# A post-norm transformer block on eight cores: inputs on one queue in order of need, products of ones at the start, row maxima of the last quad sent by DMA

## The chip, the cores and the metric

One Trainium2 chip, all eight of its cores, one launch. Core 2b+h computes half h of batch row b, so the cores share nothing during the run; each has its own copy of the weights. The time is the device time in microseconds of the slowest core.

## The reference

A block with attention and a mixture of experts, each followed by a layer norm:

```
x = layernorm(x + attention(x))      # x: 4 x 1024 x 256, 16 heads of 16
x = layernorm(x + ffn(x))
```

Attention is softmax over a sparse mask: with blocks of 128 tokens, a query sees its own block and block 0, and the queries of block 0 see everything. Query, key, value and output projections carry biases. The feed-forward part adds two shared experts (256 to 512 to 256, silu) and 64 routed experts (256 to 64 to 256, silu), each weighted by the softmax of a router, cut to the 8 largest and rescaled. All data is float32.

## The kernel before

Each core has 512 query tokens (half of block 0 and of block 4, and three blocks of its own) and all 1024 key tokens. Products run in float16 pairs: ScalarE writes the high part of a tensor, VectorE the rest (the low part), and TensorE sums high x high, low x high and high x low.

**Start (lines 364 to 400, 450 to 500, 605 to 645).** SyncE issues five input loads in the order of `INPUT_LOADS`: first half of the query/key weights (256 KB), first half of the inputs (512 KB), the second halves of both, then value and output weights (512 KB); behind them the first two of the feed-forward weight groups (`graw`, 1 MB each). ScalarE waits for VectorE to zero `braw`, issues the two bias rows and three small loads (`router_w`, `b2`, `hidden_bias`, the last into `bcol`), and then converts the inputs in their order (`input_high`), the small inputs (it waits for all three of them), and copies the six query/key projections out of PSUM (`qk_high`). VectorE writes the low parts in the same order. GpSimd splits the biases for the products that add them.

**Stacks.** The high and low halves of keys and queries are copied by DMA into `ks` and `qz`, stacked to 96 rows, so that one product gives a full score. SyncE, ScalarE and GpSimd share these transfers; after its share GpSimd splits the first six feed-forward weight groups (lines 437 to 450), and in the course of that issues a load of the next group to the buffer that it has emptied (`load_group`, line 407).

**Attention.** Four quads of heads (NQ = 4) are run in 24 steps, six to a quad. A hand-written ring of PSUM banks (`ring_entries`) interleaves, step by step, the maxima of the scores (12 per quad, products of line 983 or 987, reductions of line 659), the `rows` of maxima, the scores (line 1030), the exponentials (line 511), the value sums (line 1056) and the way back. The maxima of one quad are transposed to 16 rows (line 995), VectorE negates them and splits them into high and low (lines 671 and 673). For quads 0 to 2 SyncE copies these two parts into rows 96 and 97 of `qz` (line 380), where the score product subtracts them; the first score of a quad waits for both transfers. For the last quad the parts go to `last_rows`, and extra products with `row_pick` (line 1043) subtract them in PSUM after the score products, so that nothing waits for a transfer. The maxima of the last quad come after the scores of step 15, three steps ahead of the last quad's first score (step 18). `VALUES_AFTER` says after how many maxima each of the 16 half value projections is issued.

**After attention.** The output projection and the residual, layer norm (`nmr`, line 741, is minus mean times the reciprocal deviation), router and experts: 40 chunks of 128 hidden units on TensorE. GpSimd's split weights serve the first six groups, ScalarE and VectorE split the last four.

Of the kernel before, what the change touches and what calls it, by code (L numbers as in the profile page):

```python
# [7 lines left out]
TB = 128  # L8
# [3 lines left out]
def post_ln_block_kernel(  # L12
# [33 lines left out]
    _, NT, D = out.shape  # L46
# [30 lines left out]
    VALUES_AFTER = [0, 0, 0, 0, 2, 4, 6, 6, 6, 8, 10, 12, 14, 16, 18, 20]  # L77
# [74 lines left out]
    with ctx:  # L152
# [25 lines left out]
        last_rows, row_pick = sb("last_rows", [48, TB], f16), sb("row_pick", [48, 16], f16)  # L178
# [66 lines left out]
        s_rpick = sem("row_pick_ready")  # L245
# [46 lines left out]
        SETUP_DVE = 5  # L292

# [70 lines left out]
        def _(sp):  # L364
            for n, (is_weight, k, cols) in enumerate(INPUT_LOADS):
                dst, src = (wa, w_attn) if is_weight else (xk, x_keys)
                sp.dma_start(dst[:, k, cols], src[:, k, cols]).then_inc(s_in[n], 16)
            for g in range(2):
                sp.dma_start(graw[g][:, :], w_ffn[g, :, :]).then_inc(s_early[g], 16)
# [7 lines left out]
            for q in range(NQ - 1):  # L377
                sp.wait_ge(s_free, ring_index("rows", q) + 1)
                for j, part in enumerate((mrh, mrl[:, :])):
                    sp.dma_start(qz[KROWS + j:KROWS + j + 1, q, :, :, :], part).then_inc(s_row[q], 16)  # L380
# [80 lines left out]
        def _(act):  # L461
# [17 lines left out]
            act.wait_ge(s_bzero, 1)  # L479
            for j in range(2):  # L480
                act.dma_start(braw[64 * j:64 * j + 2, :], bias_rows).then_inc(s_blo, 16)
            act.dma_start(rwraw, router_w).then_inc(s_small, 16)  # L482
            act.dma_start(b2raw, b2).then_inc(s_small, 16)
            act.dma_start(bcol[:, :], hidden_bias).then_inc(s_small, 16)
# [13 lines left out]
            act.wait_ge(s_gx, 3)  # L498
            for row in (0, 32):
                act.activation(row_pick[row:row + 16, :], ident[row:row + 16, row:row + 16], ACT.Copy, scale=SROW)\  # L500
                    .then_inc(s_rpick, 1)
# [108 lines left out]
        def _(dve):  # L610
# [4 lines left out]
            dve.memset(last_rows[:, :], 0.0).then_inc(s_gx, 1)  # L615
            dve.memset(row_pick[:, :], 0.0).then_inc(s_gx, 1)
# [30 lines left out]
            dve.wait_ge(s_gx, 3)  # L647
# [13 lines left out]
            def max_rows(q, r):  # L661

                src = ps[0:16, ring_bank[r], 2 * TB:3 * TB]
                dve.wait_ge(s_ring, r + 1)
                if 1 <= q < NQ - 1:
                    dve.wait_ge(s_row[q - 1], 2 * 16)
                dve.reduce_max(src[:, 0:HALF], ps[0:16, ring_bank[r], 0:3 * HALF].rearrange("p (k n) -> p n k", k=3),
                               axis=AX.X).then_inc(s_fix, 1)
                dve.wait_ge(s_fix, q + 1)
                high, low = (mrh, mrl[:, :]) if q < NQ - 1 else (last_rows[0:16, :], last_rows[32:48, :])  # L670
                dve.tensor_scalar(high, src, -1.0 / SROW, None, ALU.mult).then_inc(s_mrh, 1)
                dve.wait_ge(s_mrh, q + 1)
                dve.scalar_tensor_tensor(low, src, -1.0 / SROW, high, ALU.mult, ALU.subtract)\
                    .then_inc(s_free, 1)
# [52 lines left out]
            for h in range(2):  # L727
# [7 lines left out]
                if h == 0:  # L735
# [5 lines left out]
                dve.scalar_tensor_tensor(nmr[:, t:t + 1], mv[:, t, 0:1], -1.0, rstd[:, t:t + 1],  # L741
                                         ALU.mult, ALU.mult).then_inc(s_nm, 1)
# [135 lines left out]
        def _(pe):  # L878
# [39 lines left out]

            pe.wait_ge(s_high, 2)
# [97 lines left out]
            def scores(n):  # L1017
                q, s = n // STEPS, n % STEPS
                u, c = s // 2, s % 2
                if s == 0 and q < NQ - 1:  # L1020
                    pe.wait_ge(s_row[q], 2 * 16)
# [6 lines left out]
                for i, dst, src, w in SCORE_PRODUCTS[u]:  # L1028
                    for e in range(2):
                        last = pe.matmul(ps[:, score_bank(n, e), dst:dst + w], ks[:, q, c, TB * i:TB * i + TB],  # L1030
                                         qz[:, q, c, e, src:src + w], start=q < NQ - 1 or dst == 0,
                                         stop=q < NQ - 1,
                                         skip_group_check=q == NQ - 1)
                if q == NQ - 1:
                    if s == 0:
                        pe.wait_ge(s_free, LAST_ROWS + 1)
                        pe.wait_ge(s_rpick, 2)
                    for e in range(2):
                        for i, dst, src, w in SCORE_PRODUCTS[u]:
                            for j in range(0, w, TB):  # L1040
                                width, (t, col) = min(w, TB), divmod(src + j, TB)
                                row = 4 * (2 * c + e) + t
                                last = pe.matmul(ps[:, score_bank(n, e), dst + j:dst + j + width],  # L1043
                                                 row_pick[:, row:row + 1].to_broadcast([48, 128]),
                                                 last_rows[:, col:col + width], start=False, stop=True,
                                                 skip_group_check=True)
# [291 lines left out]
```

## Time and profile before

| | us |
|---|---|
| median of 3 runs (lowest to highest) | 206.8 (206.24 to 229.41) |
| the profiled execution | 207.8 |
| its span on the slowest core (core 1) | 206.0 |
| spans of the eight cores | 199.2 to 206.0 |
| busy: TensorE, VectorE, ScalarE, GpSimd | 179.3, 126.2, 107.0, 74.7 |

The profiled execution takes 1.8 us beyond the span of its slowest core. Its busy times are sums over stages with different limits; the stages are told apart by the chain of waits and by the order of time.

### The profile page before, as it was taken

How to read it: one execution, taken by the hardware profiler on the slowest of the kernel's cores; microseconds unless marked ns; L12 is line 12 of the kernel's file. 1: busy time of each engine (PE TensorE's matmuls, PEld its weight loads, DVE VectorE, ACT ScalarE, POOL GpSimd, SP SyncE). 2: the span in 40 equal slices, each digit the busy share in tenths (PEclk: the TensorE clock that was granted, in tenths of full speed). 3: DMA queues.
4: the chain of work that ended last, by engine and by line, in shares of the span. 5: the costliest groups of instructions: out<-in, count | busy, mean ns of one | idle time of the engine just before them, and what ended most of it. 6: DMA issues, size and time to landing. Idle time of an engine off the chain costs nothing.

```text
span 206.0 us, 4268 instructions; the slowest of 8 cores (199.2 to 206.0 us)
## 1 busy us (share of the span) xinstructions
PE 179.3 (87%) x1740; PEld 120.8 (59%) x1740; DVE 126.2 (61%) x245; ACT 107.0 (52%) x169; POOL 74.7 (36%) x100
## 2 busy tenths in 40 slices
PE   0088639967999999979999999999999999999990
PEld 0034427534656577858666676666666666666680
DVE  6478916993868531264765256688778644444474
ACT  0363601123765866367966456666668544444442
POOL 8039799997999999910000000000000000000000
PEclk9999966996999999999999999999999999999998
DMA  5896278955041405050001699993844400000003
GB/s 100 108 399 253 65 163 131 103 180 224 13 169 43 180 29 199 11 200 6 0 3 25 153 210 213 212 235 40 283 89 117 90 0 0 0 3 0 0 3 102
DMA packets 8635, 22.43 MB, mean 109 GB/s; under 512 B 1460, under 2 KB 2996, under 8 KB 7336
## 3 DMA queue, kind: packets, MB, share of 16 engines
q1 hardware_dynamic: 6688, 14.79, 31.7%
q0 software_dynamic: 1200, 6.93, 9.8%
q10 hardware_dynamic: 728, 0.44, 0.8%
q8 instruction: 14, 0.23, 0.5%
q14 instruction: 5, 0.04, 0.1%
HBM read 19.11 MB, written 0.66 MB: 96 GB/s over the span
## 4 chain that ended last, share of the span: by engine, by line
PE 75%; DMA 11%; DVE 7%; ACTq 2%; SPq 1%; issue 1%; ACT 1%; DVEq 0%
PE ps L889 54%; DMA bcol<-hidden_bias 6%; PE ps L1030 5%; PE ps L1056 5%; PE ps L983 3%; DMA qz<-mrl 3%; DVE mx L659 3%; DMA qz<-xk 2%; PE ps L1043 2%; PE ps L987 1%; ACTq L482 1%; SPq L361 1%; PE ps L1004 1%; PE ps L1196 1%; DVE rwl L637 1%
## 5 line engine op out<-in xcount | busy, mean ns | idle before, releaser
L889 PE MATMUL ps<-gh,probs 128*128 128x256 f16 x320 | 54.4, 273 | 0.0
L889 PE MATMUL ps<-xh,gh 128*128 128x512 f16 (+1 forms) x172 | 47.8, 364 | 0.7 <-ACT xh L523 0.7
L554 ACT ACTIVATE wa<-ps,bcol 128x512 f32<-128x512 f32 x40 | 27.3, 686 | 34.5 <-PE ps L889 34.5
L889 PE MATMUL ps<-gl,probs 128*128 128x256 f16 x160 | 43.6, 273 | 0.0
L889 PEld LDWEIGHTS ps<-gh,probs 128*128 128x128 f16 x320 | 31.3, 98 | 11.3
L511 ACT ACTIVATE probs<-ps 128x1024 f32<-128x1024 f32 (+1 forms) x24 | 22.4, 953 | 15.1 <-PE ps L1030 11.6
L659 DVE TENSOR_REDUCE mx<-ps 128x2 f32<-128x512 f32 x32 | 20.4, 680 | 11.4 <-PE ps L983 11.4
L447 POOL TENSOR_TENSOR gl<-graw,gh 128x512 f16<-128x512 f32 x24 | 27.0, 1148 | 0.0
L889 PE MATMUL ps<-xh,gl 128*128 128x512 f16 (+1 forms) x86 | 24.3, 364 | 0.0
L889 PEld LDWEIGHTS ps<-xh,gh 128*128 128x128 f16 x172 | 16.6, 98 | 11.2 <-ACT xh L523 1.2
L775 DVE TENSOR_TENSOR probs<-xk,probs 128x512 f16<-128x512 f32 x32 | 21.9, 685 | 0.1
L565 ACT ACTIVATE probs<-xk 128x512 f16<-128x512 f32 x32 | 19.9, 623 | 2.8 <-DVE xk L770 2.8
L770 DVE TENSOR_TENSOR xk<-wa,qz 128x512 f32<-128x512 f32 x16 | 11.1, 691 | 14.4 <-ACT wa L554 14.4
L983 PE MATMUL ps<-ks,qz 128*128 128x256 f16 x64 | 12.8, 306 | 5.5 <-DMA qz<-xk 5.1
L889 PEld LDWEIGHTS ps<-gl,probs 128*128 128x128 f16 x160 | 15.7, 98 | 1.8
L1030 PE MATMUL ps<-qz,ks 128*128 128x64 f16 (+2 forms) x176 | 14.3, 225 | 2.6 <-DMA qz<-mrl 2.6
L898 PE MATMUL ps<-xh,wah 128*128 128x512 f16 (+2 forms) x20 | 5.6, 323 | 10.8 <-ACT xh L465 10.8
L439 POOL TENSOR_SCALAR graw<-graw 128x512 f32<-128x512 f32 x24 | 14.1, 615 | 1.4 <-DMA graw<-w_ffn 1.1
L442 POOL TENSOR_SCALAR gh<-graw 128x512 f16<-128x512 f32 x24 | 14.1, 609 | 0.0
L889 PEld LDWEIGHTS ps<-xh,gl 128*128 128x128 f16 x86 | 8.4, 98 | 8.9
L770 DVE TENSOR_TENSOR xk<-wa,ps 128x512 f32<-128x512 f32 x8 | 5.5, 687 | 11.9 <-PE ps L1196 11.9
L475 ACT ACTIVATE vs<-ps 128x512 f32<-128x512 f32 x4 | 2.4, 597 | 18.4 <-PE ps L889 18.4
(157 smaller groups left out, 270.1 us busy)
## 6 DMA issues: line engine op xcount, KB each, us to landing
graw<-w_ffn POOLq DMA_DIRECT2D x6, 1024.0 KB, 5.5
graw<-w_ffn SPq DMA_DIRECT2D x4, 1024.0 KB, 10.2
qz<-gate_rows SPq DMA_DIRECT2D x8, 512.0 KB, 7.0
ks<-gate_rows SPq DMA_DIRECT2D x4, 512.0 KB, 16.1
xk<-x_keys SPq DMA_DIRECT2D x2, 512.0 KB, 9.1
wa<-w_attn SPq DMA_DIRECT2D x2, 256.0 KB, 6.4
wa<-w_attn SPq DMA_DIRECT2D x1, 512.0 KB, 12.2
ks<-kh SPq DMA_DIRECT2D x2, 256.0 KB, 4.9
```

The costliest lines, as they stand in the source:

```text
L439: pool.tensor_scalar(src[:, cols], src[:, cols], SW, 1.0, ALU.mult, ALU.mult).then_inc(s_split, 1)
L442: pool.tensor_scalar(high[:, cols], src[:, cols], 1.0, 1.0, ALU.mult, ALU.mult).then_inc(s_split, 1)
L447: pool.tensor_tensor(low[:, cols], src[:, cols], high[:, cols], ALU.subtract).then_inc(s_split, 1)
L511: act.activation(probs[unit % 2][:, 2 * c:2 * c + 2, 0:w], ps[:, score_bank(n, 0):score_bank(n, 0) + 2, 0:w], ACT.Exp, scale=HD**-0.5 / SQ ...
L554: act.activation(hs[c % 4], ps[:, c % U_BANKS, :], ACT.Silu, bias=bcol[:, c:c + 1], scale=1.0 / (SX * SW)).then_inc(s_silu, 1)
L565: act.activation(hh[c % 4], hc[c % 4], ACT.Copy).then_inc(s_hh, 1)
L659: dve.reduce_max(dst, src, axis=AX.X).then_inc(s_free, 1)
L770: dve.tensor_tensor(hc[c % 4], hs[c % 4], gates, ALU.mult).then_inc(s_hc, 1)
L775: dve.tensor_tensor(hl[c % 4], hc[c % 4], hh[c % 4], ALU.subtract).then_inc(s_hl, 1)
L889: last = pe.matmul(dst, s, m, start=start and n == 0, stop=stop and n == len(terms) - 1, skip_group_check=skip)
L983: last = pe.matmul(ps[:, bank, 256 * (t % 2):256 * (t % 2) + 256], qz[:, q, c, e, TB * t:TB * t + TB], keys, start=True, stop=True)
L1030: last = pe.matmul(ps[:, score_bank(n, e), dst:dst + w], ks[:, q, c, TB * i:TB * i + TB], qz[:, q, c, e, src:src + w], start=q < NQ - 1 or ...
```

## The change

Bias rows and small inputs are issued by SyncE, between the input loads, in place of ScalarE. TensorE begins with 16 products of `ones` into a bank that is not yet in use. The last quad's maxima go the way of the others: to the shared buffers, by two transfers into `qz`, with the wait at its first score; `last_rows`, `row_pick` and the extra products go. Two half value projections move ahead of the first maxima, one more to after the fourth. `nmr` is computed by a form with one tensor operand and a per-partition scalar.

```diff
-    VALUES_AFTER = [0, 0, 0, 0, 2, 4, 6, 6, 6, 8, 10, 12, 14, 16, 18, 20]
+    VALUES_AFTER = [0, 0, 0, 0, 0, 0, 4, 6, 6, 8, 10, 12, 14, 16, 18, 20]
...
+        WARM_UPS = 16
...
                 sp.dma_start(dst[:, k, cols], src[:, k, cols]).then_inc(s_in[n], 16)
+                if n == 1:
+                    sp.wait_ge(s_bzero, 1)
+                    for j in range(2):
+                        sp.dma_start(braw[64 * j:64 * j + 2, :], bias_rows).then_inc(s_blo, 16)
+                if n == 3:
+                    sp.dma_start(rwraw, router_w).then_inc(s_small, 16)
+                    sp.dma_start(b2raw, b2).then_inc(s_small, 16)
+                    sp.dma_start(bcol[:, :], hidden_bias).then_inc(s_small, 16)
...
-            for q in range(NQ - 1):
+            for q in range(NQ):
                 sp.wait_ge(s_free, ring_index("rows", q) + 1)
...
-            act.wait_ge(s_bzero, 1)
-            for j in range(2):
-                act.dma_start(braw[64 * j:64 * j + 2, :], bias_rows).then_inc(s_blo, 16)
-            act.dma_start(rwraw, router_w).then_inc(s_small, 16)
-            act.dma_start(b2raw, b2).then_inc(s_small, 16)
-            act.dma_start(bcol[:, :], hidden_bias).then_inc(s_small, 16)
...
-                if 1 <= q < NQ - 1:
+                if q >= 1:
                     dve.wait_ge(s_row[q - 1], 2 * 16)
...
-                high, low = (mrh, mrl[:, :]) if q < NQ - 1 else (last_rows[0:16, :], last_rows[32:48, :])
-                dve.tensor_scalar(high, src, -1.0 / SROW, None, ALU.mult).then_inc(s_mrh, 1)
+                dve.tensor_scalar(mrh, src, -1.0 / SROW, None, ALU.mult).then_inc(s_mrh, 1)
...
-                dve.scalar_tensor_tensor(nmr[:, t:t + 1], mv[:, t, 0:1], -1.0, rstd[:, t:t + 1],
-                                         ALU.mult, ALU.mult).then_inc(s_nm, 1)
+                dve.tensor_scalar(nmr[:, t:t + 1], mv[:, t, 0:1], rstd[:, t:t + 1], -1.0,
+                                  ALU.mult, ALU.mult).then_inc(s_nm, 1)
...
+            pe.wait_ge(s_init, 1)
+            for _ in range(WARM_UPS):
+                pe.matmul(ps[:, 7, :], ones[:, 0:128], ones[:, :], start=True, stop=True)
             pe.wait_ge(s_high, 2)
...
-                if s == 0 and q < NQ - 1:
+                if s == 0:
                     pe.wait_ge(s_row[q], 2 * 16)
...
-                if q == NQ - 1:
-                    if s == 0:
-                        pe.wait_ge(s_free, LAST_ROWS + 1)
-                        pe.wait_ge(s_rpick, 2)
-                    for e in range(2):
-                        for i, dst, src, w in SCORE_PRODUCTS[u]:
-                            for j in range(0, w, TB):
...
-                                last = pe.matmul(ps[:, score_bank(n, e), dst + j:dst + j + width],
-                                                 row_pick[:, row:row + 1].to_broadcast([48, 128]),
-                                                 last_rows[:, col:col + width], start=False, stop=True,
-                                                 skip_group_check=True)
```

## Rows read from the trace of the kernel before

**Rows 1.** Spans and mean granted TensorE clock of cores 1 and 7.
```profile
core 1: 206.0 us, clock 0.973
...
core 7: 201.5 us, clock 0.988
```
**Rows 2.** Chain of waits, core 1: shares by line; one piece (start us, us, what).
```profile
by line: PE ps L889 53.9%; DMA bcol<-hidden_bias 6.0%; PE ps L1030 5.5%; PE ps L1056 5.4%; PE ps L983 3.1%; DMA qz<-mrl 3.0%; DVE mx L659 2.5%; DMA qz<-xk 1.5%; PE ps L1043 1.5%; PE ps L987 1.4%; ACTq L482 1.3%; SPq L361 1.1%; issue 1.0%; P
...
41.48 6.26 DMA qz<-mrl
```
**Rows 3.** Timeline, ScalarE, core 1: start us, us, operation [idle before, what ended it].
```profile
8.35 1.28 ACT L465 ACT_TABLE_LOAD   x1 [8.35 <-issue]
...
14.80 1.15 ACT L465 ACTIVATE wah<-wa 128x512 f16<-128x512 f32 x2 [0.30 <-DMA wa<-w_attn]
19.50 0.31 ACT L488 ACTIVATE rwh<-probs 128x128 f16<-128x128 f32 x1 [3.56 <-DMA bcol<-hidden_bias]
...
20.02 1.07 ACT L471 ACTIVATE kh<-ps 128x512 f16<-128x512 f32 x2
```
**Rows 4.** Timeline, ScalarE, core 3: first query/key copy.
```profile
16.52 1.06 ACT L471 ACTIVATE kh<-ps 128x512 f16<-128x512 f32 x2
```
**Rows 5.** Timeline, TensorE, core 3: first products, first maxima.
```profile
8.36 1.13 PE L898 MATMUL ps<-xh,wah 128*128 128x512 f16 x2 [8.36 <-ACT xh L465]
9.28 1.06 PE L898 MATMUL ps<-xh,wal 128*128 128x512 f16 x2
...
25.36 0.60 PE L983 MATMUL ps<-ks,qz 128*128 128x256 f16 x4 [3.63 <-DMA qz<-xk]
```
**Rows 6.** Timeline, TensorE, core 1: first maxima, first scores.
```profile
29.19 1.01 PE L983 MATMUL ps<-ks,qz 128*128 128x256 f16 x4 [5.08 <-DMA qz<-xk]
...
47.78 0.90 PE L1030 MATMUL ps<-qz,ks 128*128 128x512 f16 x2 [2.62 <-DMA qz<-mrl]
```
**Rows 7.** Timeline, TensorE, core 7: first maxima, first score of quad 1.
```profile
25.27 0.60 PE L983 MATMUL ps<-ks,qz 128*128 128x256 f16 x4 [3.77 <-DMA qz<-xk]
...
51.37 0.60 PE L1030 MATMUL ps<-qz,ks 128*128 128x512 f16 x2 [1.71 <-DMA qz<-mrl]
```
**Rows 8.** Timeline, VectorE, core 1: the ones, after `braw` is zeroed.
```profile
2.33 0.48 DVE L612 MEMSET ones<- 128x512 f16 x1
```
**Rows 9.** Timeline, TensorE, core 3: the last quad's first scores and last value sums.
```profile
66.27 0.59 PE L1030 MATMUL ps<-qz,ks 128*128 128x512 f16 x2
...
74.71 1.83 PE L1056 MATMUL ps<-probs,vs 128*17 128x128 f32 x80
```
**Rows 10.** Timeline, ScalarE, core 3: exponentials and one copy of the last quad.
```profile
67.45 2.11 ACT L511 ACTIVATE probs<-ps 128x1024 f32<-128x1024 f32 x2 [1.40 <-PE ps L1043]
69.46 0.59 ACT L519 ACTIVATE braw<-ps 128x512 f32<-128x512 f32 x1
...
73.92 1.71 ACT L511 ACTIVATE probs<-ps 128x768 f32<-128x768 f32 x2 [1.34 <-PE ps L1043]
```
**Rows 11.** Timeline, VectorE, core 3: the last quad's maxima, low part.
```profile
63.32 0.28 DVE L673 SCALAR_TENSOR_TENSOR last_rows<-ps,last_rows 16x128 f16<-16x128 f32 x1
```
**Rows 12.** Timeline, SyncE's issues, core 3: first part of quad 2's rows.
```profile
53.53 0.50 SPq L380 DMA_DIRECT2D qz<-braw  x1
```
**Rows 13.** DMA issues, 50 to 60 us, cores 3 and 1: KB, median us to landing.
```profile
qz<-mrl SPq DMA_DIRECT2D x1, 4.0 KB, 4.6
...
qz<-mrl SPq DMA_DIRECT2D x1, 4.0 KB, 1.7
```
**Rows 14.** Timeline, GpSimd, core 3: a weight group's load is issued.
```profile
63.35 0.61 POOL L407 DMA_DIRECT2D graw<-w_ffn  x1 [0.30 <-POOL gl L447]
```
**Rows 15.** Stretch of 2 us, core 1: busy times by engine, granted clock, DMA.
```profile
48.00:50.00 2.00, 2.00 (x8) 0.94 (x7) 0.69 (x1) 1.03 (x2) 1.57 (x3) 0.50 0.57 188
```
**Rows 16.** Timeline, VectorE, core 2: the two `nmr` of the first layer norm.
```profile
82.67 2.69 DVE L741 SCALAR_TENSOR_TENSOR nmr<-mv,rstd 128x1 f32<-128x1 f32 x1
...
87.72 0.16 DVE L741 SCALAR_TENSOR_TENSOR nmr<-mv,rstd 128x1 f32<-128x1 f32 x1
```

More of the change, by code:

```diff
@@ L177, in post_ln_block_kernel @@
         qz = sb("qz", [128, NQ, 2, 2, Q], f16)
-        last_rows, row_pick = sb("last_rows", [48, TB], f16), sb("row_pick", [48, 16], f16)
         cwt = sb("cwt", [128, Q], f16)[:, :]
@@ L244, in post_ln_block_kernel @@
         s_qzero = sem("queries_zeroed")
-        s_rpick = sem("row_pick_ready")
         s_isw = sem("scaled_identity_ready")
@@ L497, in _ @@
             act.activation(ident_sw, ident[:, :], ACT.Copy, scale=SW).then_inc(s_isw, 1)
[L498 to L501, printed above, removed]
             for n in range(NSTEPS):
@@ L614, in _ @@
             dve.memset(gx[:, :, :, :], -3.0e38).then_inc(s_gx, 1)
-            dve.memset(last_rows[:, :], 0.0).then_inc(s_gx, 1)
-            dve.memset(row_pick[:, :], 0.0).then_inc(s_gx, 1)
             for j, value in enumerate((EPS * (SX * SW)**2, EPS)):
@@ L646, in _ @@
                 qk_low(n)
-            dve.wait_ge(s_gx, 3)
+            dve.wait_ge(s_gx, 1)
             def maximum(q, m, r):
@@ L669, in max_rows @@
                 dve.wait_ge(s_fix, q + 1)
-                high, low = (mrh, mrl[:, :]) if q < NQ - 1 else (last_rows[0:16, :], last_rows[32:48, :])
-                dve.tensor_scalar(high, src, -1.0 / SROW, None, ALU.mult).then_inc(s_mrh, 1)
+                dve.tensor_scalar(mrh, src, -1.0 / SROW, None, ALU.mult).then_inc(s_mrh, 1)
                 dve.wait_ge(s_mrh, q + 1)
-                dve.scalar_tensor_tensor(low, src, -1.0 / SROW, high, ALU.mult, ALU.subtract)\
+                dve.scalar_tensor_tensor(mrl[:, :], src, -1.0 / SROW, mrh, ALU.mult, ALU.subtract)\
                     .then_inc(s_free, 1)
@@ L1030, in scores @@
                         last = pe.matmul(ps[:, score_bank(n, e), dst:dst + w], ks[:, q, c, TB * i:TB * i + TB],
-                                         qz[:, q, c, e, src:src + w], start=q < NQ - 1 or dst == 0,
-                                         stop=q < NQ - 1,
-                                         skip_group_check=q == NQ - 1)
-                if q == NQ - 1:
-                    if s == 0:
-                        pe.wait_ge(s_free, LAST_ROWS + 1)
-                        pe.wait_ge(s_rpick, 2)
-                    for e in range(2):
-                        for i, dst, src, w in SCORE_PRODUCTS[u]:
-                            for j in range(0, w, TB):
-                                width, (t, col) = min(w, TB), divmod(src + j, TB)
-                                row = 4 * (2 * c + e) + t
-                                last = pe.matmul(ps[:, score_bank(n, e), dst + j:dst + j + width],
-                                                 row_pick[:, row:row + 1].to_broadcast([48, 128]),
-                                                 last_rows[:, col:col + width], start=False, stop=True,
-                                                 skip_group_check=True)
+                                         qz[:, q, c, e, src:src + w], start=True, stop=True)
                 last.then_inc(s_st, 1)
```

## The prediction

> **What bounds the kernel now.** I read the spans of the cores first, because the metric is the slowest core [rows 1]: core 1 ends at 206.0 us, core 7 at 201.5 us, so a change counts only as far as it moves every core that stands near the end. Next comes the chain of waits that ended last [rows 2]. Over half of it (53.9%) is products of line 889, most of them the feed-forward stage, where TensorE works without pause and which the change does not touch. The rest is the front, up to the first layer norm, and what the change moves lies there. Two transfers stand out in the chain: `bcol` holds it for 6.0%, some 12.4 us, and the first transfer of row maxima (`qz<-mrl`) for 6.26 us; the products with `row_pick` (line 1043) are 1.5%, that is 3.1 us of 206.0.
>
> In the order of time, ScalarE is where core 1 loses its start [rows 3]. It cannot load its table before 8.35 us, being occupied with issuing five transfers; its last input weights land at 14.80; and then it waits 3.56 us for `bcol`, the last of the small inputs, so that the first query/key copy starts at 20.02. On core 3 the small inputs are there in time and the same copy starts at 16.52 [rows 4]. TensorE then waits for the stacked keys and queries: the first maxima start at 25.36 on core 3 [rows 5], at 29.19 on core 1 [rows 6], at 25.27 on core 7 [rows 7]. So the late small inputs delay core 1 by 3.9 us against core 7, which is in the main only the difference between a bad and a usual start.
>
> **Part 1: one queue in order of need.** The five issues leave ScalarE, which frees its table load from 8.35; the first input still has to land, and core 3 shows its first product at 8.36 [rows 5], so nothing is gained on a core like that by the table alone. SyncE's queue gets the five issues: the two bias rows stand before the second halves of weights and inputs, the three small ones before the last weights and the two 1 MB feed-forward groups. The two bias issues wait for the zeroed `braw`, which VectorE finishes by 2.33 [rows 8], so everything behind them on SyncE starts up to 1 us later than now (an estimate: five inputs are issued from about 0.75 on, some 0.4 us each, in the chain's first microseconds). The 768 KB of the first two loads cover that, since core 3's first product shows that they last until about 8; if that cover is gone it costs up to 1 us on the second halves. In return `bcol` lands ahead of the last weights. On core 1 the first copy then follows the landing at 14.80 by the conversion of the last weights, 1.15, and of the small inputs, 20.02 - 19.50 = 0.52 [rows 3]: 16.5, or 16.9 with 0.4 us for the small transfers now in line ahead of it. That takes 3.1 us off core 1. From there to the first maxima it took 9.2 us on core 1 and 8.8 on core 3, so maxima at 25.6 at the latest by core 3's figure: **3.6 us off core 1** (2.6 to 4.6). Core 7 has little to win: **0.6 us** (0 to 0.9), because it already starts its maxima when core 3 does.
>
> The two moved half values (`VALUES_AFTER`) run in TensorE's 3.63 us idle before the first maxima [rows 5] and cost nothing there; if the idle goes, they cost less than the 1.13 us of two 512-column products at the start [rows 5].
>
> **Part 2: sixteen products of ones.** They can start when `ones` is written, 2.33 + 0.48 = 2.81 us [rows 8]. At the start two 512-column products fill 0.92 us up to the next [rows 5]; sixteen at that rate take 7.4 us and end at 10.2, which would push core 3's first product from 8.36 by 1.8 us. If TensorE reaches its higher level on the way, the second half costs half and they end near 8.3. I take nothing lost. The gain is that the first projections run at 2.4 instead of 1.2 GHz; but the second half of the projections waits for inputs that land later, and the copies behind them wait for the last weights. So it is bounded by 1.8 us lost and by about 1 us won (half of the few microseconds until the second inputs are there), and I take 0 beyond the 0.6 us of core 7.
>
> **Part 3: the last quad's maxima as rows.** Removed are 56 products (8, 8, 10, 10, 10, 10), 3.1 us of the chain. They do not all come back. From the quad's first score, 66.27 on core 3, to the end of its last value products, 74.71 + 1.83 = 76.54 [rows 9], it takes 10.3 us. ScalarE's six exponentials (2.11 for each of two pairs, 1.71 for the last) and the copy of 0.59 between, put behind the first score one after the other, with the last value sums behind them, make about 7.7 us [rows 10]. So **2.6 us** go, with the exponentials as the next limit.
>
> Added are two transfers and a wait: the first score of the last quad now waits for both rows. In TensorE's order everything of the last quad stands behind that wait, and so do ScalarE's exponentials and VectorE's normalization of quad 2. The maxima are ready at 63.32 + 0.28 = 63.60 on core 3 [rows 11]; the score wants them at 66.27, so there are 2.67 us. The second transfer is issued about 0.55 us after the first, whose issue takes 0.50 [rows 12]. Undisturbed it lands 1.7 us later on core 1; with the weights' transfer it took 4.6 on core 3 [rows 13] and 6.26 in the chain of core 1. So the rows come 2.3 us after the maxima (no wait) or 5.2 to 6.9 us (a wait of 2.5 to 4.3 us). Which one? GpSimd issues a 1 MB group at 63.35 [rows 14], a quarter of a microsecond before core 3's maxima are ready; attention and GpSimd's weight split run in step there, which is why the earlier quads' scores wait as well (1.71 us on core 7 [rows 7]). The change moves both the split and the maxima to an earlier start, for both hang on the query/key copies, so they stay in step. I take a wait of 3.0 us on the core that decides.
>
> What the wait does to the clock is the second unknown. After a 2.62 us wait core 1 started its scores at a granted clock of 0.50, the 1.2 GHz level [rows 6, 15]; core 3 ran its first maxima at the higher level after 3.63 us idle [rows 5] (0.60 for four where core 1 needs 1.01). That makes 0 to 1.7 us (a stretch of 3.4 us at half clock, estimated from the 0.50 of 48 to 50 us and what follows); I take 0.9. The Trainium skill, "TensorE: Matmul & The Clock Gate", section "Part 1: The HAM clock gate (the “warmup” mystery)", has the throttled level as the default, released by activity; by that the upper end, 1.7, would be charged in full, and core 3's row speaks against doing so each time.
>
> Together: -2.6 + 3.0 + 0.9 = **+1.3 us** in this stage (-2.6 to +3.4). `last_rows`, its memsets and the two small activations lie beside waiting engines and count nothing. SyncE's new wait stands ahead of the gate rows, which are not there before the feed-forward stage.
>
> **Part 4: `nmr`.** On core 2 the first `nmr` took 2.69 us, the second 0.16 [rows 16]; ScalarE's normalization waits for it. The change turns it into a form with one tensor and one per-partition scalar. It saves 0 to 2.5 us on a core that meets the long form, nothing on others; I count 0 on cores 1 and 7. The Trainium skill, "SBUF — State Buffer", section "Who interferes with whom", says that a VectorE instruction with two SBUF inputs waits for a GpSimd instruction that reads SBUF, and also that `tensor_scalar` can take the shared ports in some modes: by the first the 2.5 us of core 2 are saved, by the second none. The deciding core's sum is the same by both.
>
> **The sum**, made against the profiled execution (207.8 us: the span of 206.0 and 1.8 around it; the runs' median is 206.8, 1.0 less). Core 1: 206.0 - 3.6 - 2.6 (its first row transfer no longer meets the weights; 0 to 4) + 1.3 = 201.1. Core 7: 201.5 - 0.6 + 1.3 = 202.2. Core 7's kind decides: 202.2 + 1.8 = **204.0 us**.
>
> **Rivals.**
> A. The rows land in time: the shorter start and the moved half values put the maxima a microsecond ahead of GpSimd's transfer, whose margin on core 3 is only 0.25 us. No wait, no loss of clock: core 7 198.3, core 1 at most 199.8 (its first row transfer still late): 201.0 us with some spread among eight cores. For it: undisturbed rows need 2.3 of the 2.67 us there are. Against it: one disturbed core of eight is enough.
> B. The small inputs hold the weights back. If they are slow in themselves (`bcol` needs some 12.4 us) and not because they share engines with the large loads, the last weights land behind them. Price: on core 1 19.5 + 1.3 us for 512 KB = 20.8, first copy at 22.4 instead of 20.02; other cores later by about 4: 201.5 + 4.2 + 1.3 + 1.8 = 208.8, core 1 209.4 us: slower than before. It decides as soon as the small ones land later than about 16.5. Against it: core 3's first copy at 16.52 did not wait for them.
> C. The start is not shortened on the core that decides (the change does not do what it says), as the last weights land as late as `bcol` did, and the row wait stands: 201.5 + 3.4 + 1.8 = 206.7 us.
>
> **How the numbers follow.** Forecast 0.52, its own range 202.3 to 205.8 (wait 2.5 to 4.3, clock 0 to 1.7); A 0.28; C 0.13; B 0.07. The range of 8 in 10 runs from A's lower part, 199.5, to C with some spread, 207.5. A measurement of this kernel can tell about 2% from no change, that is 202.7 and 210.9 us. Faster by over 2% is A and the lowest part of the forecast, 0.36; slower by over 2% is the upper end of B, 0.04; within 2% 0.60.
>
> **What would show it.** In the changed profile: ScalarE's table load near 1 us, no wait for `bcol`, first copies near 16.5 to 17 on all cores; sixteen products before 9 us and full-rate products behind them; first maxima at 24.5 to 25.6 on all cores; at the last quad's first score a wait for `qz<-mrl` of 2.5 to 4.3 us with GpSimd's issue within a microsecond of the rows' issue; no line 1043; `nmr` at 0.2 us. I am wrong if that wait is missing on all cores (A), if ScalarE waits for the last weights beyond 16 (B, C), or if the end of the spans is set by something after the first layer norm.

## The result and the profile after

The changed kernel takes **204.3 us** (median), the kernel before 206.6 (20 runs each): a ratio of 0.992, with a 95% interval of 0.9895 to 0.994. That is within 2%, and 0.3 us from the forecast of 204.0. The total came out; its parts did not all. In some executions of these kernels some cores are granted about 0.85 of TensorE's clock throughout and end some 20 us later; the ratios leave such executions out, and of e2, e10 and e13, which had almost no others, only the cores at the usual clock are read. The profiled execution took 203.7 us, 1.8 more than its slowest span. Among the spans, core 2 is now the slowest, core 1 has lost 7.2 us [rows 1], and one core is far ahead of all others:

```profile
core 1: 198.8 us, clock 0.982
core 2: 201.9 us, clock 0.983
...
core 5: 193.4 us, clock 0.987
...
core 7: 200.7 us, clock 0.988
```

Two marks cut each core's span into three: the first maxima (line 980 now, 983 before), and the transposition of the last quad's outputs ahead of the output projection (`ident`, `braw`; line 1105 now, 1123 before). Read from TensorE's order of time, in us before -> after:

| core | start, to the first maxima | attention, to the transposition | from there to the end |
|---|---|---|---|
| 1 | 29.2 -> 23.0 | 56.0 -> 54.9 | 120.8 -> 120.9 |
| 2 | 26.0 -> 24.7 | 52.0 -> 56.3 | 124.8 -> 120.9 |
| 5 | 25.1 -> 24.1 | 52.7 -> 48.5 | 122.2 -> 120.9 |
| 7 | 25.3 -> 25.1 | 55.4 -> 54.7 | 120.8 -> 120.9 |
| median of eight | 26.0 -> 24.2 | 53.6 -> 54.8 | 121.6 -> 120.9 |

So the start is 1.8 us shorter in the median, and attention, out of which 3.1 us of products went, is 1.2 us longer.

**The start.** On core 1 ScalarE loads its table at once, no row of `bcol` stands before the first copy, and the copy starts 5.6 us earlier than in [rows 3]:

```profile
0.74 1.28 ACT L472 ACT_TABLE_LOAD   x1 [0.74 <-PEq L1306]
...
14.46 0.60 ACT L478 ACTIVATE kh<-ps 128x512 f16<-128x512 f32 x1 [0.36 <-PE ps L908]
```

TensorE on core 1: the sixteen products of ones end at 8.75, and the two products behind them take 0.59 where those of [rows 5] took 1.13, that is the higher clock level. The last line answers to the first of [rows 6].

```profile
2.87 5.88 PE L915 MATMUL ps<-ones 128*128 128x512 f16 x16 [2.87 <-DVE ones L609]
8.58 0.59 PE L892 MATMUL ps<-xh,wah 128*128 128x512 f16 x2
...
23.02 0.81 PE L980 MATMUL ps<-ks,qz 128*128 128x256 f16 x6 [1.42 <-DMA qz<-xk]
```

**The last quad.** TensorE on the slowest core, 2, the first score of the last quad and its last value sums:

```profile
70.42 1.89 PE L1027 MATMUL ps<-qz,ks 128*128 128x512 f16 x4 [3.12 <-DMA qz<-mrl]
...
79.35 0.86 PE L1038 MATMUL ps<-probs,vs 128*17 128x64 f32 x40 [0.25 <-ACT probs L508]
```

The same on core 5, which waits for nothing there:

```profile
64.03 1.03 PE L1027 MATMUL ps<-qz,ks 128*128 128x512 f16 x4
...
70.83 0.86 PE L1038 MATMUL ps<-probs,vs 128*17 128x64 f32 x40 [0.25 <-ACT probs L508]
```

From first score to last sums it is 71.69 - 64.03 = 7.7 us on core 5, the forecast's figure against 10.3 in [rows 9]. Cores 0, 4 and 7 also need 7.7, cores 1, 3 and 6 about 8.8; core 2 needs 9.8 and waits 3.12 ahead of it. The rows of maxima are behind that wait. On core 2 VectorE finishes the low part at 64.46, and GpSimd issues 1 MB of weights at 64.25:

```profile
64.18 0.28 DVE L667 SCALAR_TENSOR_TENSOR mrl<-ps,braw 16x128 f16<-16x128 f32 x1
```
```profile
64.25 0.61 POOL L414 DMA_DIRECT2D graw<-w_ffn  x1 [0.30 <-POOL gl L454]
```

On core 5 the rows are ready at 61.36, 1.34 us ahead of the load (issued at 62.70). DMA issues of the two cores (KB, median us from issue to landing), core 2 first:

```profile
qz<-mrl SPq DMA_DIRECT2D x1, 4.0 KB, 5.3
```
```profile
qz<-mrl SPq DMA_DIRECT2D x1, 4.0 KB, 1.8
```

The same 4 KB takes 5.3 us beside the load and 1.8 without. Seven of eight cores wait at the last quad, 0.96 to 3.16 us; core 2's chain of waits holds such a transfer three times (at 44.15, 54.31, 65.03), 7.6% of the span where it was 3.0% in [rows 2]:

```profile
by line: PE ps L883 52.9%; DMA qz<-mrl 7.6%; DVE mx L654 4.6%; DMA xk<-x_keys 3.8%; PE ps L1027 3.6%; PE ps L1038 2.5%; DVE xl L621 2.3%; DVE wal L621 2.1%; SPq L360 2.0%; DMA qz<-xk 1.5%; DVE gx L654 1.4%; issue 1.3%; DVE kl L627 1.2%; PE 
...
65.03 5.34 DMA qz<-mrl
```

Behind the wait core 2 runs at the lower clock level from 70 to 76 us (the granted clock stands ahead of the last two columns, as in [rows 15]). Core 7, after a wait of 3.16 us, does not; core 6, after 1.91 us, does from 70 to 72. Core 2, then core 7, then core 6:

```profile
72.00:74.00 2.00, 2.00 (x46) 1.50 (x46) 0.00 (x0) 1.64 (x3) 2.00 (x2) 0.50 0.00 0
```
```profile
72.00:74.00 2.00, 2.00 (x62) 1.59 (x60) 0.00 (x0) 2.00 (x3) 2.00 (x2) 1.00 0.04 8
```
```profile
70.00:72.00 2.00, 2.00 (x44) 1.80 (x37) 0.00 (x0) 1.68 (x4) 2.00 (x3) 0.50 0.03 8
```

**`nmr`** takes 0.21 to 0.22 us in all sixteen calls of the first layer norm. Core 5's second call, on VectorE, lies in the middle of GpSimd's subtractions (below it, 78.11 to 82.60), where the former form was long on core 2 [rows 16]:

```profile
79.77 0.21 DVE L735 TENSOR_SCALAR nmr<-mv,rstd 128x1 f32<-128x1 f32 x1
```
```profile
78.11 4.49 POOL L454 TENSOR_TENSOR gl<-graw,gh 128x512 f16<-128x512 f32 x4
```

### The profile page after: what moved, and what is told of

It is laid out like the page before. It is cut to its first block, busy times and chain, and to the rows that moved or that the text cites. A ratio compares the mean times of both kernels' runs of the same rounds, so it can differ in the third digit from the quotient of the medians.

```text
span 201.9 us, 4187 instructions; the slowest of 8 cores (193.4 to 201.9 us)
## 1 busy us (share of the span) xinstructions
PE 180.5 (89%) x1700; PEld 118.6 (59%) x1700; DVE 126.4 (63%) x243; ACT 106.9 (53%) x167; POOL 75.0 (37%) x100
## 4 chain that ended last, share of the span: by engine, by line
PE 63%; DVE 15%; DMA 13%; SPq 3%; ACT 2%; issue 1%; DVEq 0%; ACTq 0%
PE ps L883 53%; DMA qz<-mrl 8%; DVE mx L654 5%; DMA xk<-x_keys 4%; PE ps L1027 4%; PE ps L1038 3%; DVE xl L621 2%; DVE wal L621 2%; SPq L360 2%; DMA qz<-xk 2%; DVE gx L654 1%; DVE kl L627 1%; PE ps L1178 1%; SPq L387 1%; ACT L535 1%
## 5 line engine op out<-in xcount | busy, mean ns | idle before, releaser
L883 PE MATMUL ps<-gh,probs 128*128 128x256 f16 x320 | 54.4, 273 | 0.0
L551 ACT ACTIVATE wa<-ps,bcol 128x512 f32<-128x512 f32 x40 | 27.3, 686 | 34.5 <-PE ps L883 34.5
L508 ACT ACTIVATE probs<-ps 128x1024 f32<-128x1024 f32 (+1 forms) x24 | 21.9, 951 | 16.1 <-PE ps L1027 16.0
L883 PE MATMUL ps<-xh,gl 128*128 128x512 f16 (+1 forms) x86 | 24.3, 364 | 0.0
L980 PE MATMUL ps<-ks,qz 128*128 128x256 f16 x64 | 11.2, 275 | 4.1 <-DMA qz<-xk 1.7
L1027 PEld LDWEIGHTS ps<-qz,ks 128*128 128x128 f16 x176 | 9.4, 103 | 7.1 <-DMA qz<-mrl 5.5
L1038 PE MATMUL ps<-probs,vs 128*17 128x64 f32 (+2 forms) x352 | 12.9, 289 | 0.3 <-ACT probs L508 0.3
## 6 DMA issues: line engine op xcount, KB each, us to landing
ks<-gate_rows SPq DMA_DIRECT2D x4, 512.0 KB, 14.5
```

Source lines behind the costliest of these rows:

```text
L508: act.activation(probs[unit % 2][:, 2 * c:2 * c + 2, 0:w], ps[:, score_bank(n, 0):score_bank(n, 0) + 2, 0:w], ACT.Exp, scale=HD**-0.5 / SQ ...
L551: act.activation(hs[c % 4], ps[:, c % U_BANKS, :], ACT.Silu, bias=bcol[:, c:c + 1], scale=1.0 / (SX * SW)).then_inc(s_silu, 1)
L883: last = pe.matmul(dst, s, m, start=start and n == 0, stop=stop and n == len(terms) - 1, skip_group_check=skip)
L1038: last = pe.matmul(ps[32 * g:32 * g + HD + 1, SUMS, dst:dst + w], vs[:, i, 4 * q + g, :], probs[unit % 2][:, g, src:src + w], start=u == 0 ...
```

## The experiments

Each is compared with runs of the kernel before on its chip: e1 to e4 ran on one chip, e5, e6, e8 and e10 on a second, the others on a third. A difference of medians across chips holds the chips' own difference, so there the difference by the ratios (of some 206 us) is given beside it. Medians in us, ratios with 95% intervals; the stages are medians of eight cores in one profile, cut as above.

| kernel | median | ratio | start | attention | rest |
|---|---|---|---|---|---|
| before | 206.6 | 1 | 26.0 | 53.6 | 121.6 |
| after | 204.34 | 0.9918 (0.9895 to 0.994) | 24.2 | 54.8 | 120.9 |
| last quad as before (e1) | 204.91 | 0.994 (0.9906 to 0.9974) | 23.3 | 55.1 | 120.9 |
| no products of ones (e3) | 205.44 | 0.9971 (0.9941 to 1.0001) | 26.3 | 54.4 | 121.1 |
| gated loads (e4) | 199.45 | 0.9697 (0.9638 to 0.9757) | 24.3 | 49.0 | 121.3 |
| gated, last quad as before (e5) | 202.23 | 0.9798 (0.9707 to 0.9888) | 24.5 | 52.3 | 120.9 |
| before, gated (e6) | 208.30 | 1.0116 (1.0021 to 1.021) | 27.5 | 52.2 | 125.2 |
| gated, `nmr` as before (e7) | 205.67 | 0.9974 (0.9923 to 1.0025) | 24.5 | 51.3 | 124.8 |
| gated, later bias split (e8) | 198.63 | 0.9647 (0.9569 to 0.9725) | 23.1 | 51.0 | 121.1 |
| gated, no products of ones (e11) | 201.54 | 0.9748 (0.9685 to 0.981) | 25.3 | 49.5 | 121.3 |
| before, gated, new `nmr` (e12) | 203.29 | 0.9843 (0.9778 to 0.9908) | 25.2 | 52.4 | 120.9 |

**e1_old_last.** Only the last quad goes back, to `last_rows` and the products with `row_pick`.

```diff
-            for q in range(NQ):
+            for q in range(NQ - 1):
                 sp.wait_ge(s_free, ring_index("rows", q) + 1)
...
-                if s == 0:
+                if s == 0 and q < NQ - 1:
                     pe.wait_ge(s_row[q], 2 * 16)
```

> The changed kernel with its last quad as before (extra products with row_pick, no transfer, no wait). Theory 1: the wait for the rows took the place of the products, because the row transfers meet GpSimd's weight loads; then the cores that waited 0.96 to 3.16 us at the last quad's first score lose the wait and what half clock followed, and get back the 2.6 us of products: spans of 199 to 203, no core near 193.4 (that one at about 196), time 203.0 to 204.8 us. Rival: the removed products are a plain gain; then 206.5 to 207 us.

204.91 us, just beyond the theory's 204.8 and far from the rival's 206.5; its interval and that of after overlap, so the swap of the last quad is worth nothing that these runs resolve. Where no core waits for the last quad's rows, quad 0 has become the place. Core 2, the slowest at 203.2, on TensorE:

```profile
44.96 0.60 PE L1036 MATMUL ps<-qz,ks 128*128 128x512 f16 x2 [2.73 <-DMA qz<-mrl]
```

Core 4 waits 2.48 us there; in the kernel after, cores 0 and 4 wait 3.32 and 2.39 us at this score. The collision is thus not the last quad's own: any of the four row transfers can meet a load. That the shorter start by itself moved quad 0's into one is not shown; e3 speaks against it.

**e2_old_start.** The five issues go back to ScalarE.

```diff
+            act.wait_ge(s_bzero, 1)
+            for j in range(2):
+                act.dma_start(braw[64 * j:64 * j + 2, :], bias_rows).then_inc(s_blo, 16)
+            act.dma_start(rwraw, router_w).then_inc(s_small, 16)
+            act.dma_start(b2raw, b2).then_inc(s_small, 16)
+            act.dma_start(bcol[:, :], hidden_bias).then_inc(s_small, 16)
             for step in range(OUT_STEP + 1):
...
-                if n == 1:
-                    sp.wait_ge(s_bzero, 1)
...
-                if n == 3:
...
```

> The changed kernel with bias rows and small inputs issued by ScalarE as before, all else changed. Theory 1: the order of the loads is what shortened the start (first query/key copies at 14.5 to 16.7 us, first maxima at 23 to 25 us): the copies go back to 16.5 to 20 and the maxima to 25 to 29 us on some cores, time 205.5 to 207.5 us. Rival: the start is hidden behind the later waits for rows, which hang on GpSimd's loads: 203.8 to 204.8 us, same as the changed kernel.

220.88 us, set by cores at 0.85 of TensorE's clock, and no comparison. The one of six executions without them took 204.41, as the rival had it; in it seven cores ended at 193.7 to 197.4 us and one at 202.6, which alone set the time. In the profile cores 0 to 3, 6 and 7 can be read. They begin their maxima at 24.5 to 27.3 us instead of 23.0 to 25.1, and all but core 6 still end at 194.5 to 198.5 instead of 198.8 to 201.9. On cores 0, 1, 3 and 7 the last rows were ready 1.5 to 2.4 us ahead of the load and no score waited; cores 2 and 6 waited 2.40 and 2.46 us there, and core 6 ended at 201.6. A later start that ends earlier on most cores says that the phase of rows against loads weighs more here than the start.

**e3_no_ones.** After, without the products of ones.

```diff
-            pe.wait_ge(s_init, 1)
-            for _ in range(WARM_UPS):
-                pe.matmul(ps[:, 7, :], ones[:, 0:128], ones[:, :], start=True, stop=True)
             pe.wait_ge(s_high, 2)
```

> The changed kernel without the sixteen products of ones. Theory 1 (the prediction's 0): the first projections run at 1.2 GHz, up to 1.5 us longer, but the second inputs, the low parts and the copies behind the last weights set the pace: 203.8 to 204.9 us, first maxima within 0.5 us of 23 to 25. Rival a: the products of ones are needed, first maxima 1 us later, 205.3 us. Rival b: they end at 8.6 to 9.0 us, up to 0.9 us after the first inputs are converted, and cost time: 203.4 us.

205.44 us, 1.1 more than after, as rival a had it; the first maxima come 2.1 us later in the median. TensorE on core 1: two products cost 1.13 again, and single ones still take 0.63 at 13.95 (0.38 at 15.89).

```profile
7.45 1.13 PE L891 MATMUL ps<-xh,wah 128*128 128x512 f16 x2 [7.45 <-ACT xh L471]
...
13.95 0.63 PE L891 MATMUL ps<-xh,wal 128*128 128x512 f16 x1
...
15.89 0.38 PE L891 MATMUL ps<-xh,wah 128*128 128x512 f16 x1
```

ScalarE on core 1 then waits for the products, no longer for inputs:

```profile
16.95 0.60 ACT L477 ACTIVATE kh<-ps 128x512 f16<-128x512 f32 x1 [2.95 <-PE ps L907]
```

All eight cores now wait for quad 0's rows, 0.83 to 4.05 us. GpSimd issues its first load of this stage at 37.2 to 38.8 us, as in the kernel after (37.1 to 38.7), but the rows are ready only at 36.8 to 40.9 instead of 34.3 to 38.0. So the 1.1 us holds collisions too; the gate of e11 keeps most of them out.

**e4_gated.** After, with GpSimd's weight loads held until the row transfers have landed.

```diff
+                        pool.wait_ge(s_row[0], 2 * 16)
                         load_group(2)
...
                 if g >= 1:
+                    if g < NQ:
+                        pool.wait_ge(s_row[g], 2 * 16)
                     load_group(g + 2)
```

> The changed kernel; GpSimd issues each of the weight loads 2 to 5 only after the row transfers of quads 0 to 3 have landed, so that the two never move together. Theory 1: no core waits more than 0.3 us for rows, each transfer lands in some 1.7 us, no half clock in the last quad, all cores are like core 5 of the changed kernel: spans 193 to 196, time 196 to 198 us. Rival: the rows are late for a reason of their own (SyncE's queue, many small pieces): the wait stays at 1 to 3 us and the time at 203.5 us or more, or GpSimd, held back, becomes the limit.

199.45 us, 4.9 less than after and with intervals far apart: **the collisions are the cause of what the change lost.** Attention falls from 54.8 to 49.0 us in the median, near the 48.5 of core 5 in the kernel after, and no wait for rows is over 0.56 us. The theory's 196 to 198 us were not reached: core 7 begins its maxima only at 28.0 and ends last, at 197.9. Core 2's largest, on TensorE, and GpSimd's load that now follows the rows:

```profile
38.81 0.60 PE L1030 MATMUL ps<-qz,ks 128*128 128x512 f16 x2 [0.56 <-DMA qz<-mrl]
```
```profile
39.05 0.62 POOL L414 DMA_DIRECT2D graw<-w_ffn  x1 [1.91 <-DMA qz<-mrl]
```

**e5_gated_old_last.** e4 with the last quad as in e1; the loads wait for the first three row transfers.

```diff
-                    if g < NQ:
+                    if g < NQ - 1:
                         pool.wait_ge(s_row[g], 2 * 16)
```

> Last quad as before (extra products, no transfer), and the weight loads 2 to 4 wait for the rows of quads 0 to 2. Theory 1: with no transfer disturbed, what is left of the swap is the products' cost beyond the exponentials, 2.6 us: 202.0 us (201.3 to 202.8) against 199.45 of the held-back loads with the rows sent. Rival: the products lie beside the exponentials, 199.5 us, or count in full, 202.6 us and over 10.2 us from the last quad's first score to its last sums.

202.23 us, 2.8 more than e4 (2.1 by the ratios), and 3.3 us more attention in the median: undisturbed, the swap of the last quad is worth about what its products cost. The two intervals overlap, so the size rests on the stage rows as well.

**e6_before_gated.** The kernel before with the same gate and nothing of the change.

```diff
+                        pool.wait_ge(s_row[0], 2 * 16)
                         load_group(2)
...
+                    if g < NQ - 1:
+                        pool.wait_ge(s_row[g], 2 * 16)
                     load_group(g + 2)
```

> The kernel before, with the weight loads 2 to 4 held back until the rows of quads 0 to 2 have landed; nothing else. Theory 1: the same collisions cost the kernel before some 2 to 4 us on its slowest core (waits of 0.2 to 2.6 us for rows, half clock after the longest): 202.5 to 204.5 us. Rival: before the change the waits were covered, and only the last quad's new wait was exposed: 206 us or more.

A miss: 208.3 us, slower than before, though only one core waited for rows (0.34 us). Attention is 1.4 us shorter than before in the median, the rest 3.6 longer; the start, which the gate cannot reach, is 1.5 us longer in this profile, so not all of the time is the gate's. The place of the 3.6 us is `nmr`. VectorE on core 3, then GpSimd's subtractions there:

```profile
85.99 2.65 DVE L744 SCALAR_TENSOR_TENSOR nmr<-mv,rstd 128x1 f32<-128x1 f32 x1
```
```profile
84.13 4.49 POOL L448 TENSOR_TENSOR gl<-graw,gh 128x512 f16<-128x512 f32 x4
```

`nmr` ends at 88.64, the subtractions at 88.62. That holds in every profile with the two-tensor form: a call that falls into these subtractions lasts to their end. So it did on six of eight cores in the kernel before, core 2 among them: `nmr` to 85.36, the subtractions from 80.86 to 85.34. On cores 1 and 7, which decided, attention ended after the subtractions, and `nmr` took 0.16. The gate moves GpSimd's split later and the scores earlier, and then all eight cores pay 2.6 to 3.8 us.

**e7_gated_old_nmr.** e4 with `nmr` in its former form.

```diff
-                dve.tensor_scalar(nmr[:, t:t + 1], mv[:, t, 0:1], rstd[:, t:t + 1], -1.0,
-                                  ALU.mult, ALU.mult).then_inc(s_nm, 1)
+                dve.scalar_tensor_tensor(nmr[:, t:t + 1], mv[:, t, 0:1], -1.0, rstd[:, t:t + 1],
+                                         ALU.mult, ALU.mult).then_inc(s_nm, 1)
```

> The kernel after with GpSimd's weight loads made to wait for the row transfers (as e4_gated, 199.45 us), and the first layer's nmr back in its two-tensor form. Why this run: in e6_before_gated the waits on the rows were gone, yet the time was 208.3 us, and there nmr took 2.6 to 3.8 us in one of its two calls on all eight cores (0.16 to 2.7 before). Theory (the two-tensor form pays whenever the last quad's values come early against GpSimd's splits; part 4 of the change is then worth most of its 3 us, which the waits of the kernel before had hidden on the deciding cores): nmr 2.6 to 3.8 us in one call on nearly all cores, from the backward stack to the end 124 to 126 us instead of 121.1 to 122.7, time 202 to 203. Rival (e6 was long for its late first maxima, 24.2 to 28.0 us, and nmr's length lies beside other work): 199 to 200.

205.67 us, **6.2 more** than e4 (5.7 by the ratios); the theory's direction, with a size beyond its 202 to 203. On cores 0, 2, 4 and 7 the second call takes 4.96 to 4.97 us and the rest of the span 127 to 128; on the others it stays at 0.55 or less and the rest at 121.5 to 122.5. VectorE on core 4, then GpSimd there: `nmr` begins 0.47 us ahead of the four subtractions, and ends with the last of them (89.04 and 89.02).

```profile
84.07 4.97 DVE L738 SCALAR_TENSOR_TENSOR nmr<-mv,rstd 128x1 f32<-128x1 f32 x1
```
```profile
84.54 4.48 POOL L455 TENSOR_TENSOR gl<-graw,gh 128x512 f16<-128x512 f32 x4
```

On core 3 it begins 1.06 us ahead of them, at 82.95, and is through in time:

```profile
82.95 0.55 DVE L738 SCALAR_TENSOR_TENSOR nmr<-mv,rstd 128x1 f32<-128x1 f32 x1
```
```profile
84.01 4.50 POOL L455 TENSOR_TENSOR gl<-graw,gh 128x512 f16<-128x512 f32 x4
```

Half a microsecond of phase is worth 6 us of the span. Core 4's waits (us in total, times, longest) and a stretch of 2 us behind the wait show why it is more than the 4.8 us: TensorE waits too, and resumes at the lower level.

```profile
ACT probs L540 <- DVE nmr L738: 5.9, 2, 5.2
PEld ps L1132 <- ACT probs L540: 5.4, 2, 4.8
```
```profile
90.00:92.00 2.00, 2.00 (x11) 1.57 (x10) 0.62 (x2) 1.14 (x2) 0.00 (x0) 0.50 0.59 156
```

**e12_before_gated_new_nmr.** e6 with the new `nmr` alone.

```diff
-                dve.scalar_tensor_tensor(nmr[:, t:t + 1], mv[:, t, 0:1], -1.0, rstd[:, t:t + 1],
-                                         ALU.mult, ALU.mult).then_inc(s_nm, 1)
+                dve.tensor_scalar(nmr[:, t:t + 1], mv[:, t, 0:1], rstd[:, t:t + 1], -1.0,
+                                  ALU.mult, ALU.mult).then_inc(s_nm, 1)
```

> The kernel before with GpSimd's weight loads made to wait for the row transfers (as e6_before_gated, 208.3 us) and with nmr in the new form, nothing else of the change. Theory (nmr's 3.2 us in e6 were on the path): 204.5 to 205.5, nmr 0.21 us on all cores, backward stack to the end 121 to 122 us instead of 123.7 to 126. Rival (the late start made e6 long): 207.5 to 208.5. Against e5_gated_old_last (202.2), which has the new start and the products of ones beside this, the difference is what these two are worth when no row transfer waits for weights: 2.3 to 3.3 us by the theory.

203.29 us, 5.0 less than e6 (5.6 by the ratios), even below the theory's 204.5. In the profiles the stage behind the second mark is 4.3 us shorter in the median; the start, with which `nmr` has nothing to do, is 2.3 shorter as well, so the rival's late start can be a part of what made e6 long. On core 3 the second call lies again in the subtractions (84.84 to 89.34), and takes 0.21:

```profile
86.17 0.21 DVE L744 TENSOR_SCALAR nmr<-mv,rstd 128x1 f32<-128x1 f32 x1
```
```profile
84.84 4.50 POOL L448 TENSOR_TENSOR gl<-graw,gh 128x512 f16<-128x512 f32 x4
```

So two edits that are no part of the start and take no product away, the gate and `nmr`, are worth 3.2 us to the kernel before, in the median more than the whole change. From here to e5 is 1.1 us, which holds the new start, the moved half values and the ones together; those two intervals overlap.

**e11_gated_no_ones.** e4 without the products of ones (the diff of e3).

> The kernel after with gated weight loads (e4_gated, 199.45 us), and without the 16 products of ones. Theory (the ones are worth the 1 to 2 us by which the first maxima came earlier; e3_no_ones showed 1.1 of it, the rest lost in collisions that the gate takes away): 200.5 to 201.5, first maxima 24.5 to 27 us. Rival (what e3 lost was only another phase of rows against weight loads): 199 to 200.

201.54 us, 2.1 more than e4 but 1.1 by the ratios, at the end of the theory's range; first maxima 24.0 to 27.2 us. The intervals of the two overlap, but e3 agrees in sign and stage, with 1.1 by its ratio too: the ones are worth about 1 us.

**e10_gated_old_start and e13_gated_old_start_again.** e4 with the old issues of e2, twice the same kernel.

> The changed kernel with held-back loads, but with bias rows and small inputs issued by ScalarE as before. Theory 1: with no collision to swallow it, the order of the loads is worth its 1 to 3 us of earlier first maxima on the slowest core: 200.5 to 202.5 us against 199.45. Rival: it is worth nothing even so (the inputs land when they land): 199.5 us.

> The kernel after with gated weight loads (e4_gated, 199.45 us), with bias and small inputs issued by ScalarE as before; the same kernel as e10_gated_old_start, whose times were all disturbed. Theory (the new order of issue is worth 1 to 1.5 us at the first maxima, and with no collisions all of it reaches the end): 200.5 to 201.5, first maxima 25 to 27 us on most cores (23.1 to 25.9 on seven cores in e4). Rival (the start is made up for by later waits): 199 to 200. If the runs are disturbed again, the undisturbed cores' first maxima and spans are read instead.

219.74 and 220.49 us, inconclusive: every execution had two to eight cores at about 0.85 of the clock. The other cores end at 194.2 to 199.4 us, those of e4 at 193.9 to 198.7, and the four of them in e10's profile begin their maxima at 24.0 to 28.0 us, the eight of e4 at 23.1 to 28.0. No gain of the order of issue reaches the end there; as these cores ran beside slower ones, its worth by itself stays open.

**e8_gated_late_bias.** e4 with the second half of GpSimd's bias split moved behind its stack transfers, since the low parts beside it were slow on VectorE.

```diff
-            split_bias(slice(B_OUT, BW), 1)
...
+            split_bias(slice(B_OUT, BW), 1)
             for g in range(POOL_GROUPS):
                 split_group(g)
...
+                if q == 0:
+                    dve.wait_ge(s_bstep, 6)
```

> The changed kernel with held-back loads, and the second bias split of GpSimd (output, router, shared biases, 3.3 us) moved behind its stack transfers, out of the time when VectorE writes the low parts of the inputs. Theory: VectorE's low parts take 1.1 to 1.2 us each beside GpSimd's split and 0.6 alone; two or three of eight get shorter by 0.5, first maxima about 1 us earlier: 198.4 us. Rival: the inputs' landing sets the pace, or GpSimd's weights come too late: 199.5 us or more.

198.63 us, the best median of all, and 0.9647 of before; against e4 the intervals overlap. Two low parts on core 2, first in after, then here:

```profile
16.17 2.36 DVE L621 SCALAR_TENSOR_TENSOR wal<-wa,wah 128x512 f16<-128x512 f32 x2
```
```profile
14.38 1.30 DVE L624 SCALAR_TENSOR_TENSOR wal<-wa,wah 128x512 f16<-128x512 f32 x2 [0.63 <-ACT wah L475]
```

The profile is of the longest of its four executions (200.12 us). In it the median start is 1.2 us shorter than in e4, and attention 2.0 longer; why it gives that back is open.

## Why the prediction was right in its total, point by point

**Part 1, the start: right in direction, too small for core 1.** Core 1 lost 6.2 us to its first maxima instead of 3.6 (bound 4.6). Without the ones (e3) they stand at 26.4, 2.8 us earlier than before, so the rest is in the main theirs. Core 7 lost 0.2 instead of 0.6. First copies stand at 14.5 to 16.7 us and first maxima at 23.0 to 25.1, both from 1.5 to 2 us ahead of the forecast at the early end. "Up to 1 us later" held for the second inputs only: the last weights are issued at 5.4 to 8.0 us instead of 2.6 to 3.1, behind small issues of up to 2.5 us each, and still are converted from 12.4 to 15.1 instead of 13.5 to 16.2. What the prediction did not work out is what an earlier start meets: most of e2's cores start later and end earlier, and no run shows a gain of the order of issue at the end.

**Part 2, the ones: this step failed.** It took 0 and argued that the copies wait for the last weights anyway. With the inputs ordered by need they wait for the products: 2.95 us on core 1 in e3. The ones are worth about 1 us (e3, e11): the term stands at its bound of "about 1 us won", not at 0. "Nothing lost" held: the first product comes at most a microsecond after its input.

**Part 3, the last quad: the mechanism and two of three sizes.** The removal was put at 2.6 us: 2.8 by e5 against e4 (2.1 by the ratios), and 7.7 us from first score to last sums on cores 0, 4, 5 and 7, as worked out. The wait was put at 3.0 on the core that decides: 3.12 on core 2, 3.16 on core 7, but 0.96 on core 0 and none on core 5. The load was issued within 0.25 us of the rows on core 2. The clock was put at 0.9, with 0 to 1.7 as bounds: it cost 2.1 us on core 2 (9.8 - 7.7), beyond the bound, about 1.1 on cores 1, 3 and 6, and nothing on cores 0, 4 and 7. In net the swap was to lose 1.3 us; by after against e1 it gains 0.6, which the runs do not resolve from nothing. The step that failed is that attention and GpSimd's split "stay in step": in one execution the rows were ready between 1.3 us ahead of the load (core 5) and 4.0 us behind it (core 0, which had lost 3.32 us at quad 0). Collisions at quad 0, which the sum had on core 1 alone and took away there, came on cores 0 and 4.

The Trainium skill, "DMA: Bandwidth & Descriptors", section "Issuing engines are not separate DMA queues", says that transfers issued by different engines run on the same sixteen DMA engines and interleave. The trace agrees: 4 KB from SyncE's queue took 5.3 us beside a load from GpSimd's, 1.8 without, and e4 got 4.9 us back by order alone.

**Part 4, `nmr`: 0 was right for this pair of kernels and wrong as a price.** In the kernel after, the first calls on seven cores start 0.06 to 1.6 us behind the end of the subtractions, so that the former form would not have met them there either; on core 2, which met the long form before and decides now, the 3.9 us less in the last stage and the 4.3 us more in attention can be read as largely the same time, spent waiting for GpSimd's load instead of its subtractions. Once the row waits go, the new form is worth 4.3 us in the last stage (e6, e12) to about 6 (the four slow cores of e7 against e4). The former form in the kernel after, without a gate, was not tried.

Of the two rules of "SBUF — State Buffer", section "Who interferes with whom", which the prediction set against each other, the first decides here: the Trainium skill has a VectorE instruction with two SBUF inputs contend with a GpSimd instruction that reads SBUF, and the two-tensor form did, in each case to the end of the subtractions. That `tensor_scalar` can contend as well shows in no call: 0.21 us in the middle of the subtractions, on core 5 of after and core 3 of e12.

**The sum.** Core 7's kind was to decide with 202.2; it came to 200.7, and core 2 decided with 201.9. On core 7 attention is 0.7 us shorter where 1.3 more was forecast; core 2 had no sum of its own. So that the total agrees to 0.3 us is luck, a sum of errors: more won at the start, more lost to the clock and to quad 0. Two sums of the prediction do not come out: with the 0.6 us of core 7 its own range is 202.6 to 206.1 us, and B's core 1 is 208.9; neither bears on the result. **Rival A** is seen in the profile on core 5 alone, whose 193.4 us is 4.9 below A's figure for core 7; for all cores at once it needs the gate, and then gives 199.45 instead of 201.0. **B and C** are out: ScalarE waited nowhere for the small inputs, and no core's start was longer.

## What to carry to other kernels

Where two engines run side by side without a wait between them, read how far apart their meeting points lie on every core before costing an edit: an edit that shortens one of them is paid out only as far as it does not move it into the other, and an order between them (here one wait per load) can be worth more than the edit. An edit that saves nothing now can be what lets the next one pay, so test it again once the wait that covered it is gone. And once loads no longer hold the first products, the clock at which these run is part of the path.

## What the runs showed of the hardware that was not expected

A two-tensor VectorE instruction on 128 x 1 elements, 0.16 us by itself, lasted 4.97 us: it got no turn between four GpSimd subtractions that followed one another, and waited for the end of the fourth. Two waits of 3.12 and 3.16 us in one execution left core 2 at the lower clock level for about 6 us and core 7 at the higher one, and core 6 was at the lower level behind a wait of 1.91, so the length of the wait alone does not tell the clock behind it.
